# Rows of channels with offset (0,0) copied on chip by GpSimd instead of gathered from DRAM

## The edit

GpSimd first copies each chunk of the image into `shifted`, all 128 partitions, times a column that is 1 where the offset is zero and 0 elsewhere; it waits for that copy, and then issues the gather. In partitions with offset (0,0) the gather's start index is moved by 2^25 elements, past the bound that the gather now gets; such a row is left out, so the copy stays. Each chunk's copy waits for the load of that same chunk, for image 0 too. 42 of the 128 partitions are left out.

```diff
+SKIPPED = float(1 << 25)
...
+        unmoved = sb("unmoved", [P, 1])
+        gather_shift = sb("gather_shift", [P, 1])
...
             for n in range(IMAGES):
                 pool.wait_ge(index_ready, n + 1)
-                if n > 0:
-
-                    pool.wait_ge(x_loaded[n % IMAGE_BUFS][0], 16 * image_uses(n))
                 for j, (first, end) in enumerate(CHUNK_GROUPS):
+                    pool.wait_ge(x_loaded[n % IMAGE_BUFS][j], 16 * image_uses(n))
                     if n >= SHIFT_BUFS:
 
                         pool.wait_ge(l0_filled, (n - SHIFT_BUFS) * GROUPS + end)
+                    nc.gpsimd.tensor_scalar(shift_buf(n)[:, chunk_span(j)], image(n)[:, chunk_span(j)],
+                                            unmoved[:, 0:1], 1.0, ALU.mult, ALU.mult).then_inc(unmoved_copied, 1)
+                    pool.wait_ge(unmoved_copied, n * CHUNKS + j + 1)
                     nc.gpsimd.indirect_dma_start(
                         shift_buf(n)[:, chunk_span(j)], None, x_elements,
-                        bass.IndirectOffsetOnAxis(ap=index[:, n, first:first + 1], axis=0)) \
+                        bass.IndirectOffsetOnAxis(ap=index[:, n, first:first + 1], axis=0),
+                        bounds_check=SHARE + 2 * HALO - 1, oob_is_err=False) \
                         .then_inc(gathered[n % SHIFT_BUFS][j], 16)
...
+            then(V.tensor_scalar(unmoved[:], flat_shift[:, 0:1], 0.0, None, ALU.is_equal))
+            then(V.scalar_tensor_tensor(gather_shift[:], unmoved[:], SKIPPED, flat_shift[:, 0:1], ALU.mult, ALU.add))
             dve.wait_ge(starts_ready, 1)
             for n in range(IMAGES):
-                V.tensor_scalar(index[:, n, :], start[:], flat_shift[:, 0:1], float(n * IMAGE), ALU.add, ALU.add) \
+                V.tensor_scalar(index[:, n, :], start[:], gather_shift[:], float(n * IMAGE), ALU.add, ALU.add) \
                     .then_inc(index_ready, 1)
```

More of the change, by code:

```diff
@@ L139, in build @@
         gathered = [[sem(f"gathered{s}_{j}") for j in range(CHUNKS)] for s in range(SHIFT_BUFS)]
+        unmoved_copied = sem("unmoved_copied")
         edges_fixed = sem("edges_fixed")
```

## The program it belongs to

```python
# x: (64, 64, 112, 112) f32; offsets: one (dh, dw) per channel, |dh|, |dw| <= 3
def _L0_conv_ref(x, weight, bias, offsets):
    x_padded = jnp.pad(x, ((0, 0), (0, 0), (P, P), (P, P)))       # P = 3
    h_idx = (P + offsets[:, 0])[:, None] + jnp.arange(h)[None, :]
    w_idx = (P + offsets[:, 1])[:, None] + jnp.arange(w)[None, :]
    sampled = x_padded[:, c_idx[:, None, None], h_idx[:, :, None], w_idx[:, None, :]]
    return jnp.einsum('bchw,co->bohw', sampled, weight) + bias[None, :, None, None]

x = x + _L0_conv_ref(_gn(x), L0_conv_weight, L0_conv_bias, L0_conv_offsets)
x = x + jnp.einsum('oc,bchw->bohw', w_full(L1_conv_weights), _gn(x))
```

## The kernel as it stood

| quantity | value |
|---|---|
| time, median of 3 runs (lowest to highest) | 250.06 us (249.82 to 250.35) |
| span of the profiled execution, slowest core (all cores) | 242.3 us (240.0 to 242.3) |
| own time of the profiled execution | not recorded with the profile |
| busy: TensorE / VectorE / ScalarE / GpSimd | 195.3 / 170.9 / 121.3 / 35.6 us |
| DMA traffic of the core | 77.45 MB, mean 320 GB/s |
| read from DRAM and written back by plain DMAs / gathered | 51.63 MB / 25.69 MB |

### Its profile

One profiled execution on the slowest core, in us unless ns is written; L12 is line 12 of the kernel. 1 busy time (PEld: TensorE's weight loads), 2 busy tenths in 40 slices (PEclk: granted clock), 3 DMA queues, 4 the chain that ended last, 5 costly groups with the idle time before them and its releaser, 6 DMA issues.

```text
span 242.3 us, 2019 instructions; the slowest of 8 cores (240.0 to 242.3 us)
## 1 busy us (share of the span) xinstructions
PE 195.3 (81%) x530; PEld 97.9 (40%) x530; DVE 170.9 (71%) x483; ACT 121.3 (50%) x187; POOL 35.6 (15%) x45
## 2 busy tenths in 40 slices
PE   0512993488799999999999993799967999999940
PEld 0512441333444554454455441344423544555510
DVE  4477299859998999899799961959739988723000
ACT  2020155033575776575675660556607765686640
POOL 2930060060033014000320000500023000000000
PEclk9985599689999999999999999689999999999996
DMA  6999999999999999999999999999999999999994
GB/s 100 302 331 333 328 334 342 310 344 304 321 331 331 308 340 367 330 327 289 302 339 308 322 333 290 336 320 319 289 311 314 346 408 344 347 350 352 348 360 178
DMA packets 13611, 77.45 MB, mean 320 GB/s; under 512 B 1696, under 2 KB 1824, under 8 KB 13600
## 3 DMA queue, kind: packets, MB, share of 16 engines
q1 hardware_dynamic: 9504, 51.63, 63.4%
q0 software_dynamic: 4096, 25.69, 34.1%
HBM read 51.63 MB, written 25.69 MB: 319 GB/s over the span
## 4 chain that ended last, share of the span: by engine, by line
PE 44%; DMA 32%; DVE 16%; SPq 2%; ACT 1%; issue 1%; DVEq 0%
PE slot L534 42%; DMA out<-images 19%; DMA images<-in_x 12%; DVE images L459 6%; DVE bn L376 5%; PE mean_ps L578 1%; DVE shifted L451 1%; PE stats_ps L565 1%; ACT images L292 1%; DVE shifted L447 1%; SPq L219 1%; PE stats_ps L571 1%; SPq L226 1%; ACT square_out L282 0%; DVE moments L380 0%
## 5 line engine op out<-in xcount | busy, mean ns | idle before, releaser
L534 PE MATMUL slot<-shifted,w_scaled 128*128 128x448 f32 x224 | 97.1, 567 | 9.4 <-DVE images L459 6.5
L534 PE MATMUL slot<-images,w_scaled 128*128 128x448 f32 x224 | 94.5, 562 | 0.0
L459 DVE SCALAR_TENSOR_TENSOR images<-slot,bias,images 128x896 f32<-128x896 f32 x56 | 64.0, 1143 | 21.6 <-PE slot L534 21.4
L292 ACT ACTIVATE images<-slot,bias 128x896 f32<-128x896 f32 x56 | 56.2, 1006 | 36.3 <-PE slot L534 30.2
L376 DVE BATCH_NORM_STATS2 bn<-images 128x6 f32<-128x448 f32 x112 | 62.3, 612 | 15.0 <-DMA images<-in_x 15.0
L282 ACT ACTIVATE square_out<-images,shift_guess 128x896 f32<-128x896 f32 x56 | 57.9, 1034 | 27.2 <-DVE images L459 27.2
L534 PEld LDWEIGHTS slot<-shifted,w_scaled 128*128 128x128 f32 x224 | 41.7, 196 | 47.2 <-issue 33.5
L534 PEld LDWEIGHTS slot<-images,w_scaled 128*128 128x128 f32 x224 | 43.6, 198 | 39.9 <-issue 39.7
L269 POOL DMA_INDIRECT shifted<-in_x,index x32 | 30.5, 955 | 144.6 <-issue 73.1
L297 ACT ACTIVATE small<-small 128x1 f32<-128x1 f32 x16 | 3.2, 203 | 37.3 <-DVE small L409 19.9
L578 PE MATMUL mean_ps<-x_stats_g,w_scaled 128*128 128x1 f32 x32 | 6.0, 256 | 8.1 <-DVE w_scaled L424 5.1
(11 more groups left out here) (42 smaller groups left out, 58.3 us busy)
## 6 DMA issues: line engine op xcount, KB each, us to landing
images<-in_x SPq DMA_DIRECT2D x24, 896.0 KB, 12.8
out<-images SPq DMA_DIRECT2D x24, 896.0 KB, 14.7
images<-in_x SPq DMA_DIRECT2D x8, 448.0 KB, 15.4
out<-images SPq DMA_DIRECT2D x8, 448.0 KB, 15.8
shifted<-in_x,index POOLq DMA_INDIRECT x32, 13.2
params<-in_parameters SPq DMA_DIRECT2D x1, 239.0 KB, 3.4
offs<-in_offsets SPq DMA_DIRECT2D x1, 1.0 KB, 1.8
```

The source lines that it names most:

```text
L292: nc.scalar.activation(group(image(n), g), products_in(slot_of(1, t)), ACT.Identity, bias=bias1[:, n % 2, :]).then_inc(l1_evacuated, 1)
L459: V.scalar_tensor_tensor(group(image(n), g), products_in(slot_of(0, t)), bias0[:, n % 2, :], group(image(n), g), ALU.add, ALU.add, accum_o ...
L534: ins = nc.tensor.matmul(into[:, k, :], weight, from_[:, k, :], start=True, stop=True)
```

## On the chip

Change in run time: +2.4%.

The changed kernel takes 256.75 us (median of 6 runs, 255.03 to 259.26), the kernel before, timed beside it, 249.99 us (249.82 to 250.35): a ratio of 1.024, 95% interval 1.019 to 1.030. It is slower, by 6 to 7 us. The rows are of core 3, the slowest of the profiled execution (254.0 us; its cores lie between 244.4 and 254.0 us).

What follows compares the result with a forecast made beforehand. The prediction took the core's DMA engines to bound the kernel, with TensorE the limit soon after. It summed 8 + 4 us saved, about 1 to 2 given back and a little off the last stores to minus 12: 238 us, 228 to 252.

Steps and rivals of the forecast that it cites:

- The bytes and what they are worth: In the gather: 8.4 MB of 77.45 MB fewer, worth 26 us if transfers alone set the time, which TensorE prevents.
- the middle: From 120 to 180 us: some 8 us that TensorE lost there were to come back.
- the start: At the start, where image 0 loads alone beside its gathers: 3 to 5 us were to come back.
- the sum: Whole kernel: 8 + 4 us saved, about 1 to 2 given back, a little off the last stores: minus 12.
- The copy's length: On GpSimd before each gather: 2 to 3 us a chunk, about 10 us an image, fitting a period of some 28.
- the rival: On GpSimd: copy cost grows with columns, 8.4 us a chunk, pacing the kernel at about 262 us; slower had chance 0.18.
- The delay of the gathers: Before each gather: waiting for its own chunk and a copy delays gathers and the next load, about 1 to 2 us.
- its eight operations on 128 columns: On GpSimd: they took 4.78 us, 0.6 us each, presumably much of it fixed; the basis for estimating the copy.
- load the 16 DMA engines unevenly: In the gather: uneven rows over the DMA engines may keep some of the gain; no size given.

## Looking back

### Why the prediction was wrong

**The main cause.** GpSimd's copies of the image, 32 of them of mostly 1.0 to 1.8 us, read SBUF, and VectorE's small instructions with two SBUF inputs, and some `tensor_scalar` ones, that run into a copy stand still until it ends. That added 17 to 24 us to VectorE's busy time on each core. Much of it lies on the chain that turns an image's statistics into its weights, presumably because the copies start when the image's chunks land, as do the statistics. TensorE then waits for the weights: 15.4 us for the scaled weights of layer 0 in place of 2.9. With the copies replaced by writes of nearly the same length at the same place (1.41 us on average in place of 1.58), no instruction with two SBUF inputs was held up on any core, and the kernel goes from 2.4% slower than the kernel before to 2.5% faster. That difference of 4.9 points, about 12 us, is the price of reading by ratios. The two kernels were timed in two series, so the price is not sharp: the times themselves, 256.75 and 239.45 us, differ by 17 us, and the median cores of the two traces, 250.0 and 234.4 us, by 16.

**The bytes and what they are worth: right in sum, wrong in its terms.** The forecast was that 8.4 MB less to gather would save about 12 us, not the 26 us of their transfer, since TensorE becomes the limit. Some 8 us were to come back in the middle, 3 to 5 us at the start, where image 0 loads alone. The gather fell from 25.69 to 17.27 MB, and with the copies left out (two images aside) the kernel is 4.6% faster than before, 11 us of the 246.1 that the kernel before took beside it. But the start gave nothing. The load of image 0 did end sooner, at 14.8 us in place of 18.3 in the chains of the two traces, yet its weights were begun at 21.9 us with writes and 22.7 us without copies where it had been 22.2, and those of image 1 came 1.3 and 2.3 us later than before. The middle gave more than its term: from the weights of image 5 to those of image 7 it took 47.1 us without copies where it had taken 58.6. (TensorE's loss from 120 to 180 us before was 2.5 + 4.1 = 6.5 us, not 8.) That the sum came out near 12 is luck, two errors that cancel.

**The copy's length: a little shorter than estimated, and the rival wrong.** It was estimated at 2 to 3 us a chunk; it takes 1.75 to 1.79 us for 1792 columns on the slowest core (2.12 at most on the others) and 1.02 for 896. The other side of the forecast, a copy of 8.4 us a chunk that lets GpSimd pace the kernel at 262 us, does not occur: GpSimd is busy for 90 us of 254. The kernel did get slower, but by another mechanism.

**The delay of the gathers: put too low.** It was put at 1 to 2 us. Waiting for each chunk's own load, added alone to the kernel before, changed nothing (ratio 0.999, 0.994 to 1.005). With a write in front of each gather the kernel is 2.1 points slower than with the copies left out, about 5 us. A write still holds up a few `tensor_scalar` instructions, but the cores on which these lost nothing were no faster (235.0 and 236.1 us, against 232.4 and 232.2 us where they lost 6 us). So what is left is the delay that a write, and the wait for it, put in front of each gather.

**The step that failed.** The sum priced the copy on the engine that runs it, and found room there: 10 us an image in a period of 28. It had no term for what the copy does to another engine. VectorE was taken to run as before. In the trace before GpSimd did nothing but issue gathers while VectorE's chain ran, so no row of that chain could show otherwise. There was one small hint, in the setup: while GpSimd made its eight operations on 128 columns, a `tensor_scalar` of VectorE (`group_mean`, 128x128) took 0.47 us on six cores and 0.28 us on the other two. The missing term is some 20 us of stalls a core, of which 12 to 17 us reach the time. Without it the forecast would have held: 238 us (228 to 252) for a kernel before of 250 is a ratio of 0.95, and the same change took 0.954 with the copies left out and 0.975, or 244 us, with writes in their place.

**What stays open.** Whether the rows left out load the 16 DMA engines unevenly, and whether that costs part of the gain, was not tried. Nor was a copy on another engine. That it is the reading that holds VectorE up, and not another difference between a multiplication and a fill, rests on this one pair of instructions.

### What to carry to other kernels

Before work that reads SBUF is moved to an idle GpSimd, count which instructions of VectorE have two SBUF inputs and where they stand: here a tiny one in a chain of dependent steps waited until GpSimd's instruction ended, and took up to 2.5 us where it takes 0.16. A free slot in GpSimd's timeline says nothing on that; lay both timelines side by side and compare where instructions end. A small instruction whose mean grows from 0.16 to 1.26 us while its shape is the same, as `shift_guess` here, is held up, though the profile counts it as busy. And a forecast can be near in its sum with wrong terms: compare the time at which each image reaches a step, not only the end.

### What the runs showed of the hardware

- A stall can begin before the copy's span. In the changed kernel `moments`, a VectorE instruction on three columns, began at 180.13 us, 0.54 us before the copy's span (180.67), while GpSimd's row still showed the issue of a gather; it ended with the copy. Of the 130 VectorE instructions that were lengthened there on eight cores, 50 began up to 0.81 us before the span of the copy that they ended with. In the kernel before, where GpSimd issues gathers alone, none was longer by 0.1 us once the setup was over. So it is presumably the next copy that holds already, and the start of a GpSimd span is not the start of its hold.
- A row that the gather's bounds check leaves out moves no bytes (17.27 MB in place of 25.69), though the gather's queue still lists 4096 packets: those under 512 B rose by 1176 (1696 to 2872), for 1344 rows left out (42 in each of 32 chunks). The issue itself went from 0.96 to 1.09 us on average, but not because of the rows left out: with the copy and the full gather it took 1.10 us, and with the skip and a write 1.01.
- A GpSimd instruction that only writes did not touch VectorE's instructions with two SBUF inputs (`shift_guess` 159 ns, as in the kernel before), but did stretch `tensor_scalar` ones, up to 2.55 us. The Trainium skill, SBUF — State Buffer, "Who interferes with whom", says both: two inputs contend with reading alone, the 2-port modes with GpSimd's instructions in general. The run agrees on the first; whether the stretched ones ran in a 2-port mode, it doesn't show.
